# Moving the early loads of a fused attention and expert kernel between two DMA queues

### What does this kernel compute?

```python
xn = layernorm(x)
c_kv = xn @ W_kv_down
k, v, q = c_kv @ W_k_up, c_kv @ W_v_up, xn @ W_q            # 16 heads x 8
k_rope = rotary(c_kv @ W_k_rope); q_rope = rotary(xn @ W_q_rope)   # 32, shared by the heads
scores = (q . k per head + q_rope . k_rope) / sqrt(40)      # causal
attn = softmax(scores) @ v @ W_o
w, top = softmax(top2(xn @ Wg.T))
ffn = sum over the two experts of w * ((silu(xn @ W1 + b1) * (xn @ W2 + b2)) @ W3 + b3)
out = x + attn + ffn
```

### Which lines change?

SyncE now issues group 0's heads, and two of the four pieces of its rotary rows in each half, before it issues the second planes' store; ScalarE issues the other two pieces, for the first half between its first rotary copy (`rope_back(0)`) and `rope_high(1, 1)`, for the second half after `rope_back(1)`. Group 1's nine loads and b3 move from SyncE's queue, where they stood behind the first maxima's store, to ScalarE's, after it has written v and ahead of the scaling of the expert weights. For the groups from 2 on SyncE waits until the maxima rows of the store before have landed, and then issues the loads as before.

```diff
--- before.py
+++ after.py
@@ -432,6 +432,32 @@
                 skip_runtime_bounds_check_because="DVE has clamped the expert to E - 1")
             return values
 
+        ROPE = (((0, 2), 0, (0, 64)), ((0, 1), 1, (64, 96)), ((1, 3), 1, (64, 128)), ((2, 3), 0, (0, 32)))
+
+        def load_rope(queue, g, pieces, done, a=0, z=T):
+
+            b, slot0 = g // GPB, G4 * (g % GPB)
+            for rows, part, src in pieces:
+                n = src[1] - src[0]
+                queue.dma_start(stacks(slot0, (HROW + rows[0] * DR, HROW + rows[1] * DR), part)[:, :, a:z],
+                                rope_s[src[0]:src[1], b * T + a:b * T + z].unsqueeze(1).broadcast_to([n, G4, z - a])
+                                ).then_inc(done, 16)
+
+        def load_heads(queue, g):
+
+            b, slot0 = g // GPB, G4 * (g % GPB)
+            if b == 0:
+                queue.dma_start(stacks(slot0, (QK_ROWS, ALL_ROWS), 1),
+                                kappa.unsqueeze(1).broadcast_to([2, G4, T])).then_inc(load[g], 16)
+            heads = qkbuf[b, G4 * (g % GPB):G4 * (g % GPB + 1)].rearrange("j d t -> d j t")
+            st = stack_a[:, :] if slot0 == 0 else stack_b[:, slot0 - G4:slot0]
+            for r, which in ((0, QLO), (1, QHI)):
+                queue.dma_start(st[r * HD:(r + 1) * HD].rearrange("d j q t -> d j (q t)"),
+                                heads[:, :, which * T:(which + 2) * T]).then_inc(load[g], 16)
+            for part, which in ((0, QHI), (1, KHI)):
+                queue.dma_start(st[2 * HD:3 * HD, :, part], heads[:, :, which * T:(which + 1) * T]
+                                ).then_inc(load[g], 16)
+
         block = ctx.enter_context(nc.Block())
 
 
@@ -447,38 +473,6 @@
             sp.dma_start(xbuf.rearrange("(q p) d -> p q d", p=PART),
                          zeros[:, :].unsqueeze(1).broadcast_to([PART, SLOTS * SH, 2 * D])).then_inc(filled, 16)
 
-            def load_group(g):
-                b, slot0 = g // GPB, G4 * (g % GPB)
-
-
-                for a, z, done in ((0, BANK, load[g]), (BANK, T, load0b)) if g == 0 else ((0, T, load[g]),):
-                    if g == 0 and a == 0:
-                        load_heads(g)
-                        sp.wait_ge(rope_done, 1)
-                    for rows, part, src in (((0, 2), 0, (0, 64)), ((2, 3), 0, (0, 32)), ((0, 1), 1, (64, 96)),
-                                            ((1, 3), 1, (64, 128))):
-                        n = src[1] - src[0]
-                        sp.dma_start(stacks(slot0, (HROW + rows[0] * DR, HROW + rows[1] * DR), part)[:, :, a:z],
-                                     rope_s[src[0]:src[1], b * T + a:b * T + z].unsqueeze(1)
-                                     .broadcast_to([n, G4, z - a])).then_inc(done, 16)
-                if g:
-                    load_heads(g)
-
-            def load_heads(g):
-                b, slot0 = g // GPB, G4 * (g % GPB)
-                if b == 0:
-                    sp.dma_start(stacks(slot0, (QK_ROWS, ALL_ROWS), 1),
-                                 kappa.unsqueeze(1).broadcast_to([2, G4, T])).then_inc(load[g], 16)
-
-                heads = qkbuf[b, G4 * (g % GPB):G4 * (g % GPB + 1)].rearrange("j d t -> d j t")
-                st = stack_a[:, :] if slot0 == 0 else stack_b[:, slot0 - G4:slot0]
-                for r, which in ((0, QLO), (1, QHI)):
-                    sp.dma_start(st[r * HD:(r + 1) * HD].rearrange("d j q t -> d j (q t)"),
-                                 heads[:, :, which * T:(which + 2) * T]).then_inc(load[g], 16)
-                for part, which in ((0, QHI), (1, KHI)):
-                    sp.dma_start(st[2 * HD:3 * HD, :, part], heads[:, :, which * T:(which + 1) * T]
-                                 ).then_inc(load[g], 16)
-
             def store_maxima(g, c):
                 sp.wait_ge(*taken(ring_at["mT", g, c]))
                 sp.dma_start(maxbuf[g, c].rearrange("s j (i t) -> (s j i) t", t=PART), max_t[:, c, :]
@@ -510,16 +504,13 @@
                     sp.wait_ge(s, CPB * (b + 1))
                 sp.dma_start(qkbuf[b].rearrange("h d t -> (h d) t"), planes[b].rearrange("p k t -> p (k t)")
                              ).then_inc(qk_store[b], 16)
-            sp.wait_ge(qk_store[0], 16)
-            load_group(0)
-
-            sp.wait_ge(qk_store[1], 16)
-            sp.dma_start(b3_all, b3).then_inc(ld_b3, 16)
-            sp.wait_ge(v_ready, NC)
-            sp.wait_ge(rope_done, B)
-            sp.wait_ge(xn_ready, NT)
+                if b == 0:
+                    sp.wait_ge(qk_store[0], 16)
+                    load_heads(sp, 0)
+                    sp.wait_ge(rope_done, 1)
+                    load_rope(sp, 0, ROPE[:2], load[0], 0, BANK)
+                    load_rope(sp, 0, ROPE[:2], load0b, BANK, T)
             store_maxima(0, 0)
-            load_group(1)
             for n in range(NG * NCOL):
                 if n == SCATTERED:
                     sp.wait_ge(scattered, 16 * TOPK * NT)
@@ -540,7 +531,9 @@
                             if g >= GPB:
                                 sp.wait_ge(qk_store[1], 16)
                                 sp.wait_ge(s_ready, exps(NCOL * (g - GPB + 1)))
-                            load_group(g)
+                            sp.wait_ge(mrow[item[1]][1], 16)
+                            load_rope(sp, g, ROPE, load[g])
+                            load_heads(sp, g)
                     if item[0] == "turn" and 2 * item[1] + XIN < SLOTS:
                         sp.wait_ge(ring_ready, ring_at[item] + 1)
                         for k in range(2):
@@ -675,8 +668,11 @@
             rope_high(0, 1)
             rope_high(1, 0)
             rope_back(0)
+            act.wait_ge(rope_done, 1)
+            load_rope(act, 0, ROPE[2:], load[0], 0, BANK)
             rope_high(1, 1)
             rope_back(1)
+            load_rope(act, 0, ROPE[2:], load0b, BANK, T)
             act.activation(x_rows[:, :, 0:D], xn[:, :, :], ACT.Copy).then_inc(xrow_done, 1)
             for c in range(NC):
                 act.wait_ge(v_ready, c + 1)
@@ -691,6 +687,14 @@
                     ins = act.activation(silu[:, k, j, :], bank(k, j * SLOT, (j + 1) * SLOT), ACT.Silu,
                                          bias=b1_e[:, k, j:j + 1], scale=IA1)
                 ins.then_inc(silu_done, 1)
+
+            act.wait_ge(rope_done, B)
+            act.wait_ge(xn_ready, NT)
+            act.wait_ge(qk_store[0], 16)
+            load_rope(act, 1, ROPE, load[1])
+            load_heads(act, 1)
+            act.wait_ge(qk_store[1], 16)
+            act.dma_start(b3_all, b3).then_inc(ld_b3, 16)
 
             def ring_results(items):
 
```

### What does the profiler show before the change?

How to read it: one execution, slowest core, us unless ns; L and a number is a source line. 1 busy time by engine, 2 the same in 40 slices (tenths; PEclk the granted TensorE clock), 3 DMA queues, 4 the chain that set the end, 5 groups by cost and what they waited for, 6 DMA issues and landing times.

```text
span 428.2 us, 7931 instructions
## 1 busy us (share of the span) xinstructions
PE 361.4 (84%) x2760; PEld 188.5 (44%) x2761; DVE 284.2 (66%) x599; ACT 238.5 (56%) x425; POOL 120.5 (28%) x149
## 2 busy tenths in 40 slices
PE   0999567959888988998688999998999999898795
PEld 0479223313423343344333888885533333332242
DVE  3787688786978777666265545456688888887011
ACT  1356086145545656776377534346566666574882
POOL 1000345000487584021002000002706626722201
PEclk9999769689988999999699999999999999999998
DMA  8959625530083037228410011122920740110100
GB/s 283 372 212 183 133 58 131 114 78 2 13 190 92 32 91 172 74 64 188 73 51 26 0 49 49 54 78 73 192 40 27 172 65 26 28 28 1 51 24 26
DMA packets 36135, 38.67 MB, mean 90 GB/s; under 512 B 3432, under 2 KB 27624, under 8 KB 35464
## 3 DMA queue, kind: packets, MB, share of 16 engines
q1 hardware_dynamic: 33768, 33.37, 32.1%
q0 software_dynamic: 2048, 4.20, 3.8%
q10 hardware_dynamic: 288, 0.69, 0.4%
HBM read 14.00 MB, written 11.67 MB: 60 GB/s over the span
## 4 chain that ended last, share of the span: by engine, by line
PE 57%; DVE 16%; issue 8%; DMA 6%; POOL 5%; ACT 5%; SPq 3%; DVEq 0%; POOLq 0%; ACTq 0%
PE ps L992 13%; PE ps L1040 8%; DVE maxima L1340 6%; PE ps L914 5%; DVE maxima L1345 5%; PE ps L869 5%; PE ps L924 4%; POOL xbuf L608 4%; PE ps L859 3%; ACT probs L758 3%; PE ps L860 2%; PE ps L861 2%; PE ps L915 2%; DMA stack_a<-rope_s 2%; SPq L461 2%
## 5 line engine op out<-in xcount | busy, mean ns | idle before, releaser
L758 ACT ACTIVATE probs<-ps 128x512 f32<-128x512 f32 (+1 forms) x304 | 163.5, 578 | 108.6 <-PE ps L1040 105.0
L1340 DVE TENSOR_REDUCE maxima<-ps 128x1 f32<-128x1024 f32 (+3 forms) x128 | 126.7, 1020 | 43.7 <-PE ps L917 42.7
L630 POOL TENSOR_SCALAR_AFFINE_SELECT probs<-probs 128x512 f32<-128x512 f32 x64 | 40.6, 637 | 232.4 <-ACT probs L758 232.3
L992 PE MATMUL ps<-probs,v_aug 128*9 128x512 f32 (+3 forms) x816 | 82.1, 480 | 8.8 <-ACT o_sb L717 5.4
L1040 PE MATMUL ps<-stack_b 122*128 122x512 f16 (+3 forms) x288 | 78.6, 334 | 0.0
L1345 DVE TENSOR_REDUCE maxima<-ps 128x2 f32<-128x256 f32 (+1 forms) x64 | 51.0, 823 | 21.0 <-PE ps L926 20.7
L914 PE MATMUL ps<-stack_b 120*128 120x512 f16 x96 | 37.9, 395 | 9.1 <-DVE maxima L1340 8.7
L691 ACT ACTIVATE silu<-ps,b_e,scales 128x256 f32<-128x256 f32 x48 | 24.5, 561 | 29.8 <-PE ps L861 29.8
L1286 DVE SCALAR_TENSOR_TENSOR hid<-ps,b_t,silu 128x256 f32<-128x256 f32 x48 | 21.0, 480 | 28.1 <-PE ps L869 24.2
L1040 PEld LDWEIGHTS ps<-stack_b 122*128 122x128 f16 x288 | 24.9, 99 | 25.2 <-ACT probs L758 10.6
L619 POOL DMA_INDIRECT y_in<-ybuf,rows_i x32 | 32.3, 1010 | 7.2 <-issue 7.2
(11 more groups left out here) (159 smaller groups left out, 457.8 us busy)
## 6 DMA issues: line engine op xcount, KB each, us to landing
stack_b<-rope_s SPq DMA_DIRECT2D x12, 512.0 KB
xbuf<-zeros SPq DMA_DIRECT2D x1, 3072.0 KB, 20.3
stack_b<-rope_s SPq DMA_DIRECT2D x12, 256.0 KB
xin<-xbuf SPq DMA_DIRECT2D x24, 128.0 KB, 2.2
ybuf<-xs SPq DMA_DIRECT2D x6, 512.0 KB, 3.2
raw<-w SPq DMA_DIRECT2D x2, 1024.0 KB, 8.8
qkbuf<-planes SPq DMA_DIRECT2D x2, 1024.0 KB, 5.5
stack_a<-rope_s SPq DMA_DIRECT2D x6, 256.0 KB, 7.4
```

The source lines that it names most:

```text
L630: pool.affine_select(out=p, in_=p, compare_op=ALU.is_ge, fill=0.0, base=0, pattern=[[0, G4], [1, PART]], channel_multiplier=-1).then_inc(m ...
L758: act.activation(probs[:, n % 3, j0:j0 + heads, at:BANK], bank(sbank[u], 0, heads * width).rearrange("p (j n) -> p j n", j=heads), ACT.Exp ...
L992: mm = pe.matmul(bank(b, a, z, p0=32 * j, p1=32 * j + HD + 1), v_aug[:, tile, G4 * (g % GPB) + j, :], probs[:, n % 3, j, a:z], start=(kt = ...
L1340: ins = dve.tensor_reduce(maxima[:, g % 2, j, i:i + 1], ps[:, b0 * BANK:b0 * BANK + (i + 1) * PART], AX.X, ALU.max)
```

### How long did it take before?

| what | value |
|---|---|
| time, median of 3 runs | 428.93 us (426.16 to 430.74) |
| the profiled execution's own time | 430.0 us |
| its span | 428.2 us |
| granted TensorE clock, mean over the span | 0.948 of full speed |
| busy: PE / DVE / ACT / POOL | 361.4 / 284.2 / 238.5 / 120.5 us |
| chain that ended last, by engine | PE 57%, DVE 16%, issue 8%, DMA 6%, POOL 5%, ACT 5%, SPq 3% |

### Did it help?

Slower: a run takes 1.4% more time than it did.

The changed kernel takes 435.22 us (median of 6 runs, 433.56 to 438.48) where the kernel before takes 429.35 us beside it (median of 6, 426.16 to 430.86). The ratio is 1.0145 with a 95% interval of 1.0113 to 1.0177: it is slower by one and a half per cent. The profiled execution has a span of 436.7 us and is the slowest of its six, so differences of spans overstate the loss by 2.6 us; single waits can be compared. The granted clock, 0.948, and the busy times of all engines (PE 360.7, DVE 284.4, ACT 239.2, POOL 120.8 us) are those of before to within 1 us. So in these two executions the time went into waiting.

What follows compares the result with a forecast made beforehand. The prediction took two exposed TensorE waits for loads as the limit where the change acts. Gains of 0.4 + 1.9 = 2.3 us took 428.9 to 426.6 us; it forecast 426.5 us, range 422 to 430.

Steps and rivals of the forecast that it cites:

- two exposed waits for loads: TensorE, where the change acts: 3.09 us for group 0's rotary rows before the maxima, 1.87 us for group 1's heads.
- the first wait: TensorE before the maxima at 45.77 us: the 3.09 us for group 0's rotary rows shrinks, but not by all of it.
- the second: TensorE before group 1's first matmul at 74.61 us: the 1.87 us wait for its heads goes.
- group 1's second wait goes, and that is worth up to 1.87 us: Group 1's loads, issued from ScalarE, end near 54.5 us, far ahead of need; TensorE gains up to 1.87 us.
- ScalarE's issues 3.4 us ahead of v: Four group 0 issues at 0.86 us each cost ScalarE 3.4 us, so v ends at about 45.4 us, from 42.00.
- the maxima begin 0.4 us earlier: TensorE's maxima, which began at 45.77 us, start about 0.4 us earlier, as v ends at about 45.4 us.
- the router's matmuls slip by about 1.7 us, which stays below v: The second rotary copy slips, moving the router's matmuls from their end at 42.68 us by about 1.7 us, below 45.4.
- ahead of need still: The later groups' loads start a little later but still come before they are needed; no cost was counted.
- the strongest way to a slower kernel: ScalarE's issues take half as long again, weight scaling slips some 6.6 us: about 435.5 us; slower by over 1% got 0.10.
- the predicted 54.5: Group 1's issue on ScalarE begins at about 45.4 us, takes 9.1 us and ends near 54.5 us.

### Why was the prediction wrong?

The prediction took two exposed waits for loads, counted them as gains of 0.4 and 1.87 us, and forecast 426.5 us (422 to 430). The kernel takes 435.22 us, 1.45% more than before. It was read rightly that the first wait would shrink and the second go: TensorE's waits of 3.09 us for group 0's rotary rows and of 1.87 us for group 1's heads are both absent after the change. What failed is that the moves were priced by the issuing engines' time alone, and what else the moved loads and waits would hold up was put at nothing. Each of the three parts of the change made a new wait, and none gained.

**The main cause: group 1's transfers in front of a small store.** The step "group 1's second wait goes, and that is worth up to 1.87 us" left out what the early transfers meet. From 42 us on, 1.9 MB for group 1 and 0.5 MB of b3, behind the second planes' store and the rest of group 0, keep the DMA engines busy until 65 us. In the middle of that comes the store of the first maxima, 8 KB, which TensorE needs back before it can make its first scores for the exponential. It lands after 8.25 us where it took 1.35 us, and TensorE waits 5.58 us for the rows. ScalarE waits at the same time for b3, for 2.76 us. Of the lag of 6.83 us that group 0's maxima then have, group 1's presence gives back some 2 us, and 4.67 us are left when group 1's first maxima end. In time: with this part alone in the kernel before, 431.18 us against 428.64 (0.56%, interval 0.24 to 0.88%); with this part taken out of the changed kernel (b3 ahead of the store, at 50.00 us, and group 1 behind it, both from SyncE), the store lands in 1.4 us and the time is 432.31 us, 0.88% (0.55 to 1.21) over the kernel before instead of 1.45% (1.13 to 1.77). Before, SyncE issued these loads only after the store had landed; they waited in line, but their wait cost TensorE only 1.87 us.

The Trainium skill (DMA: Bandwidth & Descriptors, section "Issuing engines are not separate DMA queues") says that DMAs from all issuing engines run on the same 16 DMA engines and that spreading them saves only the time to issue. This case agrees: with group 1 issued by SyncE instead of ScalarE, still ahead of the store, the store lands at 67.2 us instead of 66.9, and the time is 435.65 us. The same page of the Trainium skill (section "Queues, rings and completion order") says that a DMA engine goes round its queues packet by packet, where a packet is a bundle of several of the pieces that the profile counts. In this trace half of the store's pieces moved within 1 us of the issue, but the other half not before 64 us: for these no turn came while the loads lasted. The Trainium skill says in the same section that the write which signals completion lands only after all earlier writes of that engine, over all its queues. The trace needs no such rule, since half of the store's data itself was late.

**The four issues for group 0.** The prediction gave ScalarE's issues 3.4 us ahead of v, which was near (v ended at 44.95 us instead of 42.00), and let the maxima begin 0.4 us earlier. In the profiled execution they began at 46.66 us, 0.89 us later. The step that failed there is "the router's matmuls slip by about 1.7 us, which stays below v": they ended 3.39 us later, at 46.07 us, and the logits came last. The first two issues take 1.43 us and stand in front of the second rotary conversion, so TensorE idles for 1.90 us where it idled for 0.28 us, which is near the slip of the prediction. The rest is the clock, which the prediction left out of this step: it was granted at 0.64 of full speed from 40 to 44 us, a stretch partly at 1.2 GHz, and the values and the router's matmuls took 3.23 and 4.08 us instead of 2.00 and 3.82. Where the clock held, the step came true: counted from TensorE's first rotary conversion, the maxima began 0.5 to 1.1 us earlier than before in three of the five kernels with these four issues, and 0.6 and 3.3 us later in the two whose clock fell at 39.5 us.

With this part alone the kernel takes 430.92 us, 0.76% over the kernel before (0.37 to 1.15); with the same early order but all issues on SyncE, 428.91 us against 428.64 (0.03%, -0.24 to 0.31). So the issues on ScalarE are the cost, and the order is worth nothing measurable. How these two us build up stays open: the one profile of the part alone is of an execution of 429.27 us, 1.65 us under its median; its clock stood at 1.00 until 44 us, its maxima began early by that count, and it shows no lag after group 1's first maxima (83.84 against 83.71 us).

**The wait ahead of the later loads.** The prediction said that the later groups' loads start a little later, "ahead of need still". They are, for their own use. But the loads of the experts' token slots stand behind them on SyncE's queue, and TensorE was already waiting 4.9 us for those before. With the new wait, which adds 1.4 us at group 5, this grows to 8.7 us. With the wait alone taken out it is 5.6 us and the time is 433.0 us, 1.01% (0.72 to 1.30) over the kernel before instead of 1.45%.

The first two parts by themselves cost 0.56 and 0.76%, and taking out the third saves 0.44%: 1.8% together, against 1.45% measured. With intervals of 0.3 to 0.4% on each kernel that is no contradiction, and it also means that their ranking by time is not settled. That group 1's loads and the four issues each cost time is clear of the noise; for the wait ahead of the later loads the trace shows the longer wait, but the gain in time without it is at the edge of the noise. That group 1's loads are called the main cause rests on the trace, where they make the longest new wait of the first 100 us, 5.58 us.

The outcome that the prediction named as the strongest way to a slower kernel, issues that take ScalarE half as long again and so delay the weight scaling, came near in time, 435.5 us, but not in cause. The nine issues ended at 54.3 us, near the predicted 54.5, by luck: they began 3 us earlier than predicted, at 42.33 us, and took 12.0 us instead of 9.1. The scaling of the weights then began 1 us later than before, on account of VectorE.

### What carries over to other kernels?

Before a large load is moved earlier, list the small transfers on the critical path that will be in flight with it: here 2.4 MB of loads that were not yet needed made an 8 KB store take 8.25 us instead of 1.35 us. Another issuing queue gave it no way past. And a wait on an issuing queue was paid here by what stood behind it (the token slots), and issues on a computing engine by what that engine feeds next (1.90 us of idle time on TensorE): look at the next few items on that queue, not only at the load that is moved.

### What did the runs show of the hardware?

The backlog has a tail: after the change the busy share of the DMA engines is 1.07 until 58 us and then 0.58 and 0.46 until 65 us, and the store of 32 rows, though issued at 58.65 us, lands only after that tail. The trace of the DMA queues after the change shows why, in three stretches: from 58.65 to 60 us, from 60 to 64 us and from 64 to 67 us. The rows give packets, MB and the share of the 16 engines' time; q10 is ScalarE's queue with the loads, q1 is SyncE's with the store.

```profile
q10 hardware_dynamic: 30, 0.09, 50.0%
q1 hardware_dynamic: 24, 0.00, 1.8%
...
q10 hardware_dynamic: 129, 0.30, 52.7%
...
q10 hardware_dynamic: 39, 0.13, 12.5%
q1 hardware_dynamic: 24, 0.00, 0.8%
```

The loads kept half of the engines' time busy until 64 us. Of the store's 48 packets (the profile's count of single pieces), its 32 rows of 256 bytes and 16 of 4 bytes, 24 went within about 1 us of the issue; none went from 60 to 64 us, and the other 24 went between 64.4 and 66.2 us, as the loads ran out. Before the change all 48 went by 58.8 us. The Trainium skill (DMA: Bandwidth & Descriptors, section "Why a DMA increments its semaphore by 16 and not by 1") says that a DMA is split over at most 16 engines by a number that divides its outer size, and is done when the last of them is. By that the heads' loads, of 8 rows each, would use 8 engines, which fits the share of one half; whether these loads or b3 behind them kept that half busy, no run here separates.

TensorE's clock made the same sequence take quite different times: after an idle time of 1.90 to 1.92 us, the router's 32 matmuls took 3.64 us (twice), 4.08, 4.17 and 6.83 us in the five kernels that have the four issues for group 0 on ScalarE, the last at a granted clock of 0.50 throughout, the lower of the two levels. But the idle time is not shown to be the cause: in the three kernels with an idle time of 0.28 us the same matmuls took 3.64, 3.82 and 4.37 us, the last at 0.50 from 41 us on.
